# Attention with a routed feed-forward layer: the routing steps moved within each pass on PE, ACT and DVE

**Trace summary.** How to read it: one execution, slowest core, us unless ns; L and a number is a source line. 1 busy time by engine, 2 the same in 40 slices (tenths; PEclk the granted TensorE clock), 3 DMA queues, 4 the chain that set the end, 5 groups by cost and what they waited for, 6 DMA issues and landing times.

```text
span 514.0 us, 19008 instructions
## 1 busy us (share of the span) xinstructions
PE 387.7 (75%) x7098; PEld 304.7 (59%) x7099; DVE 352.5 (69%) x785; ACT 288.1 (56%) x660; POOL 263.1 (51%) x373
## 2 busy tenths in 40 slices
PE   0646768699999999998859499666989899999100
PEld 0312433367777777776637387555878788899100
DVE  4897667568889989988936547734666666666144
ACT  1223446567788677777536564534667667766100
POOL 2699990021425866867632877773434544444400
PEclk9967789699999999999988889978999999999855
DMA  9533314000000110101022121244212221210088
GB/s 260 171 102 102 91 47 181 2 3 6 3 5 4 36 35 26 37 30 31 25 55 59 37 57 38 64 121 118 62 53 55 59 62 55 63 45 32 31 253 237
DMA packets 38684, 35.39 MB, mean 69 GB/s; under 512 B 4209, under 2 KB 33777, under 8 KB 38481
## 3 DMA queue, kind: packets, MB, share of 16 engines
q1 hardware_dynamic: 31184, 19.08, 13.4%
q0 software_dynamic: 5696, 13.64, 7.9%
q10 hardware_dynamic: 1728, 1.60, 1.0%
HBM read 21.55 MB, written 12.75 MB: 67 GB/s over the span
## 4 chain that ended last, share of the span: by engine, by line
PE 32%; POOL 19%; issue 18%; DVE 13%; DMA 8%; ACT 5%; SPq 3%; ACTq 1%; DVEq 1%; POOLq 0%
POOL slots L544 11%; PE R L820 6%; PE R L806 4%; PE R L807 4%; PE R L808 4%; PE M L696 2%; DMA slots<-rows,posi 2%; DMA qc<-ys 2%; PE M L607 2%; DVE vz L1342 2%; DVE early L1108 2%; PE M L699 2%; DMA stackq<-in_stackq 2%; POOL x L488 2%; DVE rden L1161 2%
## 5 line engine op out<-in xcount | busy, mean ns | idle before, releaser
L554 POOL DMA_INDIRECT ys<-kc,early x78 | 78.7, 1009 | 84.8 <-DMA ys<-kc,early 45.7
L1154 DVE TENSOR_REDUCE negx<-R 128x8 bf16<-128x1024 f32 x64 | 78.0, 1218 | 18.2 <-PE R L674 17.6
L1347 DVE TENSOR_TENSOR pr<-vz,pr 128x512 f16<-128x512 f32 x78 | 54.0, 692 | 47.5 <-ACT pr L1009 47.3
L1009 ACT ACTIVATE pr<-vz 128x512 f16<-128x512 f32 x78 | 49.1, 630 | 51.8 <-DVE vz L1342 50.2
L544 POOL DMA_INDIRECT slots<-rows,posi x64 | 64.8, 1012 | 24.2 <-issue 17.2
L988 ACT ACTIVATE pr<-R 128x1024 f32<-128x1024 f32 x64 | 65.6, 1025 | 18.0 <-PE R L684 15.5
L1342 DVE SCALAR_TENSOR_TENSOR vz<-R,qc 128x512 f32<-128x512 f32 x78 | 53.7, 688 | 20.0 <-ACT qc L1004 11.2
L820 PE MATMUL R<-wdx,pr 128*128 x936 | 60.9, 223 | 5.3 <-DVE pr L1347 4.3
L696 PE MATMUL M<-pr,vz 128*32 128x128 f32 x1024 | 54.4, 283 | 9.9 <-DVE oT L1167 9.4
L820 PEld LDWEIGHTS R<-wdx,pr 128*128 128x128 f16 x936 | 57.0, 101 | 7.6 <-issue 6.2
L699 PE MATMUL M<-pr,oz 128*32 128x128 f32 x1024 | 53.0, 277 | 0.0
(11 more groups left out here) (206 smaller groups left out, 983.5 us busy)
## 6 DMA issues: line engine op xcount, KB each, us to landing
early<-slots SPq DMA_DIRECT2D x39, 132.0 KB, 2.3
qc<-ys SPq DMA_DIRECT2D x16, 256.0 KB, 4.8
x<-in_x SPq DMA_DIRECT2D x4, 512.0 KB, 8.4
ctxT<-in_ctxT SPq DMA_DIRECT2D x8, 256.0 KB, 3.3
rows<-in_wgT POOLq DMA_DIRECT2D x4, 512.0 KB, 4.4
rows<-in_wuT POOLq DMA_DIRECT2D x4, 512.0 KB, 4.1
wdx<-in_wdT SPq DMA_DIRECT2D x1, 2048.0 KB, 8.2
out<-x SPq DMA_DIRECT2D x8, 256.0 KB, 4.5
```

The source lines that it names most:

```text
L554: pool.indirect_dma_start(out=ys[:, :], out_offset=bass.IndirectOffsetOnAxis(ap=xt[:, ring, h, P:P + 1].bitcast(I32), axis=0), in_=yw[:, p ...
L1154: dve.tensor_reduce(negx[:, half, 64 * half:64 * half + 64].rearrange("p (i w) -> p i w", i=2)[:, :, 0:HG], R[:, 2 * (u % 3):2 * (u % 3) + ...
L1347: dve.tensor_tensor(hidl[:, 2 * par + hf], hid[:, 2 * par + hf], hidh[:, 2 * par + hf], ALU.subtract).then_inc(s_hl, 1)
```

**Timings so far.**

- measured, median of 3: 514.16 us
- profiled execution, its own time: 516.19 us
- its span: 514.0 us
- PE busy: 387.7 us (75%)
- DVE busy: 352.5 us (69%)
- ACT busy: 288.1 us (56%)
- POOL busy: 263.1 us (51%)
- 150 to 200 us: PE, DVE, ACT, POOL busy: 46.70, 46.09, 37.45, 32.96 us
- 200 to 250 us: PE, DVE, ACT, POOL busy: 45.31, 44.93, 36.66, 32.91 us
- mean granted clock of PE from 150 to 250 us: 1.00

**Computes.**

```python
# x, ctx: 32 x 128 x 128 (f32); 16 heads of width 8; 8 experts, width 512, top 2
q = layernorm(x) @ w_q.T + b_q;  k = ctx @ w_k.T + b_k;  v = ctx @ w_v.T + b_v
scores = einsum('bhqd,bhkd->bhqk', q, k) * scale        # causal mask
x = x + (softmax(scores) @ v) @ w_o.T + b_o
f = layernorm(x).reshape(-1, 128)
logits = f @ gate_w.T;  top_v, top_i = top_k(logits, 2);  probs = softmax(top_v)
for e in range(8):                                       # weights we of expert e, 0 where it is not chosen
    acc += we[:, None] * ((silu(f @ wg[e].T) * (f @ wu[e].T)) @ wd[e].T)
x = x + acc
```

**Patch.** PE does turn, gate and rank of pass u behind the shift of pass u instead of ahead of the transposition of the maxima. In front of them stands a wait for ACT's copy of the projection, the one of this pass included. ACT copies the projection ahead of exp as before, and what turn, gate and rank left in PSUM behind exp. DVE does inversion and normalisation first and then its routing steps. After the attention passes (u >= NU) the order on PE and ACT is the one of before.

```diff
 # PE, aside(u)
                 for b in due(u, u_project, NB):
                     project_out(b)
+                if u >= NU:
+                    gate_steps(u)
+
+            def gate_steps(u):
+
+                after(pe, s_pjc, before(u + 1, u_project, NB) if u < NU else 0)
                 for b in due(u, u_turn, NB):
                     turn_rows(b)
                 for b in due(u, u_logits, NB):
                     logits(b)
                 for q in due(u, u_rank, NQ):
                     rank(q)
...
                 if u < NU:
                     shift(u)
+                    gate_steps(u)
 
                 if u >= 1:
                     after(pe, s_no, (u - 1) // 2)
                     pv(u - 1)
 # ACT
-            def aside(u):
+            def aside(u, part=None):
...
+                if part != 1:
+                    for b in projected:
+                        act.wait_ge(s_pj, b + 1)
+                if part != 0:
+                    for b in turned:
+                        act.wait_ge(s_tq, b + 1)
+                    for b in logit:
+                        act.wait_ge(s_lg, b + 1)
+                    for q in ranked:
+                        act.wait_ge(s_rk, q + 1)
+                if part != 1:
+                    for b in projected:
+                        after(act, s_x2, b - 1)
+                        act.activation(pj[:, b % 2, :], M1[:, PROJ:PROJ + P], ACT.Identity).then_inc(s_pjc, 1)
+                if part == 0:
+                    return
                 for b in turned:
...
                 act.activation(negT[:, u % 2, :], M1[:, MAXT:MAXT + P], ACT.Identity).then_inc(s_mTc, 1)
-                aside(u)
+                aside(u, 0)
...
                                R[:, 2 * (u % 3):2 * (u % 3) + 2, :], ACT.Exp).then_inc(s_pr, 1)
+                aside(u, 1)
                 rows_of(u)
 # DVE
             for u in range(NU):
-                aside(u)
                 if u % 2 == 1 and u >= 3:
                     invert((u - 3) // 2)
                     norm((u - 3) // 2)
+                aside(u)
                 if u + 1 < NU:
                     maxima(u + 1)
```

**Estimate beforehand.** Two engines run close to full: DVE bounds odd passes, and on even passes DVE waits for PE's scores. Gain 1.5 to 2.2 us, loss 0.5, net 1.0 to 1.7, about 1.35 off 514.16: 512.8 us, range 510.6 to 514.8.

**Effect.** Run time went up by 1.1%.

The kernel became slower: 520.03 us (median of 6, 517.18 to 523.14) against 514.35 us, ratio 1.0114 with a 95% interval of 1.0069 to 1.0159.

A forecast was written before the change was run, and what follows sets the result against it.

The forecast's parts named there:

- a gain of 1.5 to 2.2 us: Even passes with moved steps where DVE waits for scores: six in the loop, each saving 0.25 to 0.37 us.
- a loss of 0.5 us: DVE's first table: its 0.48 us wait for the rank copy grows behind a 1.02 us exp; 0.5 us lost, once.
- ACT's copies: Copies behind exp delay the next copy of the maxima some 0.3 us in one pass of eight, where PE waits anyway.
- PE idles there on odd passes: Behind the shift on odd passes, PE waits for DVE's normalised output (18 waits, 6.2 us), leaving room for moved steps.
- DVE's wait for the scores that was to vanish: DVE's 0.37 us wait, in the one even pass of eight that holds moved steps and leaves DVE waiting, would go.
- Slack on even passes: Behind the shift on even passes, PE was said to have some slack for turn, gate and rank; no size given.
- the strongest way to the other side: Even passes: products end late, inversion waits 0.2 us in 24 routing passes; with late rank copy 516.5 us; slower: 0.16.
- The rank copy ahead of the first table: Before DVE's first table, the 0.48 us wait for ACT's rank copy grows behind exp; loss 0.5 us, once.
- The inversion first costs nothing: On DVE, inversion ahead of the routing steps costs nothing and only frees PE where DVE is the limit.

**Why the prediction was wrong.**

I forecast 512.8 us, and the kernel took 520.03 us, ratio 1.0114 (1.0069 to 1.0159). **The main cause is PE's order.** Turn, gate and rank were put between the shift and the products with V, a place taken to be idle, and it is hardly idle: they hold up the products, and both engines that live on those products then wait. The step of the prediction that failed is that this place costs nothing: its sum had a gain of 1.5 to 2.2 us and a loss of 0.5 us, and no term for the products. Measured on the stretch from the first to the last reduction of maxima, "the stage" (162.06 us before, 170.52 us after, one profiled execution of each kernel), in this order: DVE's new order alone -1.44 us; PE's steps moved on top of it +7.74 us; ACT's copies moved behind exp on top of both +2.16 us. The sum is the +8.46 us of the change. The times of the whole kernel agree on the main part (512.74 us with DVE's order alone, 518.78 us with PE's steps moved too), but they do not show the last one: the ratios to the kernel before are 1.0113 without and 1.0114 with the late copies. The shares hold for this order of adding; with the copies late first, they come out otherwise, as told below. Up to 2.1 of the 7.74 us come not from the steps' own length but from pauses of PE that grew with the new order (last points below).

**"PE idles there on odd passes": mis-sized.** PE had waited 6.2 us in 18 passes for the normalised output, a mean of 0.34 us that looks like room for the steps. The mean hides a few passes: one wait was 1.44 us, those in the rank passes were about 0.6 us, and the others only 0.13 to 0.23 us. These rows, of the timeline of PE before the change, are of a rank pass and of an ordinary one:

```profile
203.58 0.43 PE L696 MATMUL M<-pr,vz 128*32 128x128 f32 x8 [0.60 <-DVE oT L1167]
...
228.62 0.42 PE L696 MATMUL M<-pr,vz 128*32 128x128 f32 x8 [0.17 <-DVE oT L1167]
```

The steps take up to 0.38 us, so the excess moved the products back, and with them the projection and the next transposition of maxima, which on even passes is the very thing that DVE waits for. With the steps moved in odd passes alone, the stage took 5.85 us more than without. The excess is the smaller part of this, some 0.12 us in an odd pass with turn and gate product; up to 3.3 us are pauses of PE. In the change DVE's wait for the scores that was to vanish was 0.43 us instead of 0.37 us.

**"Slack on even passes": there was next to none.** Before, the products of such a pass ended at 231.83 + 0.40 = 232.23 us, and the inversion began at 232.37 us, at once behind the reduction: the slack was at most 0.14 us, and 0.38 us of work was put ahead. In eleven other even passes between 150 and 250 us the inversion began only 0.06 or 0.07 us behind the products, as close as where it waits for them after the change (217.17 and 217.24 us). The inversion waited 4.9 us between 150 and 250 us after the change, and the list of waits of before has no such wait in that range. This was the mechanism of the strongest way to the other side that I had named, at 0.2 us in each of 24 passes. The trace shows it in fewer passes and larger: six inversions behind passes with moved steps waited 0.41 to 0.42 us each, 2.5 us in all. The other 2.4 us are three waits (0.55, 0.92 and 0.94 us) behind even passes that hold none of the moved steps; there PE paused amid the products, as below:

```profile
184.23 0.96 DVE L1174 RECIPROCAL rden<-M 128x128 f32<-128x128 f32 x1 [0.92 <-PE M L699]
```

(Timeline of DVE after.) With the steps moved in even passes alone the stage took 2.39 us more; in that kernel the predicted gain of 0.20 us (an interval of 2.47 against 2.67 us) is seen, and 0.34 us is lost in the interval after it.

**ACT's copies: a wait overlooked.** I looked at what late copies do to ACT's own next step (0.3 us in one pass of eight, put at nothing). I did not look at PE, which at the head of every pass waits for all earlier copies out of the PSUM tile that the projection, the turn, the gate product and the transposed maxima share. Behind exp (1.02 us) these copies end only just before the products do (217.09 against 217.17 us), but PE goes on 0.35 us after the copies: 0.27 us idle at the head of a pass. On top of the rest this cost 2.16 us in the traces. With the copies moved alone the stretch took 15.1 us more, since PE then also has turn and gate product behind that wait and ahead of the transposition; DVE waited 13.2 us for scores there instead of 4.9 us, and the kernel took 528.64 us. Some 3.3 of the 15.1 us lie at one place, where a wait of 2.40 us for the rank copy made PE wait 2.97 us and the granted clock fell to 0.50 in that wait. In that company PE's new order saves 4.0 us (173.16 against 177.15 us). That is why the two parts cannot be priced one by one.

The Trainium skill, page "PSUM — Partial Sum Buffer", section "PSUM bank collisions raise a hardware error", says that two engines must not be in the same bank and the same 32 partitions at one time, even at different columns. That is why this wait can't simply be left out. No run here shows a collision.

**The rank copy ahead of the first table.** I allowed 0.5 us; the wait grew from 0.48 to 1.24 us, by 0.76 us, once. With DVE's order alone it is gone, and that interval between reductions fell from 3.67 to 3.25 us. Where the copies were late and DVE's order was the old one, the same wait was 2.28 us (in the change with DVE's order undone) and 2.40 us (with the late copies alone): DVE then still had the normalisation to do behind it, for which PE waited 2.66 and 2.97 us.

**"The inversion first costs nothing": right in sign, missed as a gain.** Alone it made the kernel 0.26% faster (512.74 us, ratio 0.9974, 0.9953 to 0.9995). In the rank passes the normalisation starts 0.37 us sooner after the start of the reduction ahead of it (2.25 instead of 2.62 us), and PE's waits for it fell from 6.2 us (longest 1.4 us) to 3.8 us (longest 0.2 us) between 150 and 250 us. Of the 1.44 us of the stretch only 0.14 us lie in the 40 intervals from pass 16 to 56.

**What was not in the sum at all: pauses of PE.** Between 140 and 262 us the products with V took 2.31 us longer than at their median pace after the change, and 0.24 us before it; the score matmuls of one pass were stretched by another 0.54 us. PE pauses in the midst of them, up to 0.7 us, with nothing that the profile shows as the releaser. After the change, timeline of PE:

```profile
182.44 0.40 PE L699 MATMUL M<-pr,oz 128*32 128x128 f32 x7
183.49 0.27 PE L699 MATMUL M<-pr,oz 128*32 128x128 f32 x1 [0.65 <-issue]
```

With PE's steps moved in all passes or in odd passes only, on DVE's new order, the products were prolonged by 2.05 to 2.59 us, with the steps in even passes only by 0.43 us, with DVE's order alone by 0.42 us. With the stretched score matmuls of the same time counted too, it is 3.85 us for odd passes only against 0.53 us with DVE's order alone, so up to 3.3 of the 5.85 us of the odd passes go with the pauses. With the steps in all passes it is 2.62 us, so up to 2.1 of the 7.74 us. Two kernels must be read otherwise: of the 3.21 us of the change without DVE's order 1.7 us, and of the 1.39 us of the late copies alone 1.2 us, are no pauses but products at the 0.50 clock.

What makes PE pause was tested by no run, but the traces point to one thing. The page lists q8 as an instruction queue; after the change it moved 56 packets of 16 KB, about one in 4.2 us during the stage:

```profile
q8 instruction: 56, 0.92, 0.7%
```

From 105 to 262 us the eight kernels together have 36 gaps of over 0.21 us between the starts of two neighbouring matmuls within the scores, within the shift or within the products. Every one of the 36 ends 2.3 to 3.0 us after such a packet began, though the packets begin 3.3 to 7.1 us apart. The pauses that end at 183.49 and 205.67 us, for example, follow packets of 180.9 and 202.8 us. By chance about one gap in six would fall so. This fits PE waiting for its instructions; why the new order waits more, and whether the same waits were hidden before in PE's waits for the norm, stays open.

**From the stage to the end.** The 8.46 us appear as 4.9 us in the one profiled span and 5.7 us in the medians. The profiled execution had begun the stage 1.1 us sooner, and its last part, from the last reduction to the end, was quicker by some 2.4 us. This need not be scatter. In the eight profiled kernels that part took 249.9 to 256.1 us, and in seven of them it is mostly the shorter the later the last reduction started (256.1 us behind 255.06 us, 249.9 us behind 268.74 us); only the slowest kernel, with 255.3 us behind 273.67 us, does not fit. Whether the part behind the stage makes good some of the loss stays open.

**To carry to other kernels.**

An idle stretch summed over many passes is no room: read the gap in one ordinary pass (0.17 us here) and compare it with what is to be put there (up to 0.38 us), and do the same for the slack of whoever takes the result of the work behind it (0.14 us at most here, and none in most passes). When a copy is moved, look for every engine that waits for it, above all one that waits at the head of its pass because of a shared PSUM tile. Moves on several engines should be tried one by one: here one of three parts gained 0.3%, and PE's part buried it.

**What the hardware showed that I had not expected.**

The pauses of PE inside a run of small matmuls, up to 0.7 us idle, with no releaser in the profile (15 or 24 matmuls of a pass at their normal pace, then nothing, then the rest), and in the same passes of several kernels: near 182 and 204 us after the change, near 182 and 203 us with the copies ahead of exp, near 182 us with DVE's order undone. These are passes 32 and 40. In pass 32 the products are prolonged in all eight kernels, by 0.13 to 0.93 us. Each pause ends 2.3 to 3.0 us after the start of a 16 KB packet of the instruction queue q8.

The Trainium skill, page "Runtime: NRT & Kernel Launch", section "Instruction fetch mechanics", says that instructions are fetched in blocks of 256 while the engine executes the current one, and that this is mostly hidden. The trace agrees with the size: at that figure the 56 packets of the queue hold 14336 instructions (an estimate), and PE ran 7098 matmuls and 7099 weight loads. It does not agree that fetch is hidden here, if the pauses are fetches, as their fixed distance to the packets suggests; no run tests it.

The granted clock of PE fell from 1.00 to 0.50 while PE waited 2.66 us in one kernel and 2.97 us in another, and it came back only some 10 and 7 us later. One wait at the wrong place thus slows the passes behind it too: the products of a pass took up to 1.94 us at the 0.50 clock (the 1.2 GHz level) instead of 1.08 us at 1.00.
